# Routing the tokens of a two-layer model inside the attention loops, and inverting softmax sums in a compact form

## What was changed

`route` and `assign` are replaced by `routing`, whose steps are booked in both attention loops for each sequence as soon as that sequence's output is there, through the loop's own PSUM banks. It numbers tokens by rank and (expert, tile) column, which needs no total over the sequences, and sums the columns in a table of 128 x 256. A short `conclude` behind the loop turns that table, brings the columns into the order of the slot tiles with one matmul, and finds each tile's expert. The rows of the normalized tokens, and the copy of the residual, are sent to memory a sequence at a time. The first attention's probabilities get slots for six heads in place of eight, the second's for six key tiles in place of eight, and its buffer of shifts two places in place of three. In the second attention the sums of a unit are taken from two partitions by a transfer into 128 x 8 numbers, inverted there, sent to memory and spread to 64 partitions each by a broadcasting transfer.

```diff
+def routing(nc, ctx, tag, hid, const, w, first_layer, scratch, table, pipe, turned=None, turned_free=None,
+            later=None, later_free=None):
...
+    def take_stats(dve, q, ts):
+        wait_taken(dve, ("O", (q, ts.start // 2)))
+        for t in ts:
+            nc.vector.bn_stats(stats[:, t, :], hid[:, q * T + t, :]).then_inc(s["stats_done"], 1)
+
+    def moments(dve, q):
+        if q:
+            dve.wait_ge(s["rstd_done"], 4 * q)
+        for t in range(T):
+            dve.wait_ge(s["stats_done"], q * T + t + 1)
+            nc.vector.bn_aggr(mv[:, t, :], stats[:, t, :]).then_inc(s["moments_done"], 1)
...
+    def normalize(act, q, ts):
+        act.wait_ge(s["rstd_done"], 4 * (q + 1))
+        if q:
+            wait_filled(act, ("RX", (q - 1, 1)))
+            act.wait_ge(s["sent"], 16 * q)
+        for t in ts:
+            nc.scalar.activation(rows[:, t, 0:DIM], hid[:, q * T + t, :], ACT.Identity, bias=rstd[:, 1, t:t + 1],
+                                 scale=rstd[:, 0, t:t + 1]).then_inc(s["rows_done"], 1)
...
+    def turn(pe, q, half, o):
+        pe.wait_ge(s["rows_done"], T * (q + 1))
+        part = slice(0, CA) if half == 0 else slice(CA, DIM)
+        for t in range(T):
+            ins = nc.tensor.transpose(o[0:part.stop - part.start, t * P:(t + 1) * P], rows[:, t, part],
+                                      const["ident"][:, :])
+        return ins
+
+    def copy_a(act, q):
+        use = ("RX", (q, 0))
+        wait_filled(act, use)
...
+    def gate(pe, q, o):
+        for half in range(2):
+            wait_taken(pe, ("RX", (q, half)))
+        nc.tensor.matmul(o[0:GATE_HID, :], w["gate_a"][:, :], xTa, start=True, stop=False)
+        return nc.tensor.matmul(o[0:GATE_HID, :], w["gate_b"][:, :], xTb, start=False, stop=True)
...
+    def logits(pe, q, o):
+        if first_layer:
+            wait_taken(pe, ("RG", q))
+        else:
+            for half in range(2):
+                wait_taken(pe, ("RX", (q, half)))
+        for t in range(T):
+            tok, lg = slice(t * P, (t + 1) * P), o[:, t * E:(t + 1) * E]
+            if first_layer:
+                ins = nc.tensor.matmul(lg, gT[:, tok], w["gate2"][:, :], start=True, stop=True)
+            else:
+                nc.tensor.matmul(lg, xTa[:, tok], w["router_a"][:, :], start=True, stop=False)
+                ins = nc.tensor.matmul(lg, xTb[:, tok], w["router_b"][:, :], start=False, stop=True)
+        return ins
...
+    def shift(dve, q):
+        use = ("RL", q)
+        wait_filled(dve, use)
+        lg = bank(use)[:, 0:T * E].rearrange("p (t e) -> p t e", t=T)
+        chain(dve, nc.vector.tensor_reduce(top[:, :], lg, AX, ALU.max))
+        nc.vector.tensor_tensor(e[:, :, :], lg, top[:, :].unsqueeze(2).broadcast_to(wide),
+                                ALU.subtract).then_inc(taken(use), 1)
+
+    def exponential(act, q):
+        wait_taken(act, ("RL", q))
+        nc.scalar.activation(e[:, :, :], e[:, :, :], ACT.Exp).then_inc(s["exp_done"], 1)
+
+    def choose(dve, q):
+        dve.wait_ge(s["exp_done"], q + 1)
+        chain(dve, nc.vector.tensor_reduce(norm[:, :], e[:, :, :], AX, ALU.add))
+        chain(dve, nc.vector.reciprocal(norm[:, :], norm[:, :]))
+        chain(dve, nc.vector.tensor_tensor(e[:, :, :], e[:, :, :], norm[:, :].unsqueeze(2).broadcast_to(wide),
+                                           ALU.mult))
+        for t in range(T):
+            ins = nc.vector.max(best[:, t, :], e[:, t, :])
+        chain(dve, ins)
+        for t in range(T):
+            ins = nc.vector.max_index(where[:, t, :], best[:, t, :], e[:, t, :])
+        chain(dve, ins)
+
+    def mark(dve, q):
+        chain(dve, nc.vector.tensor_copy(wheref[:, :, :], where[:, :, :]))
+        if q:
+            wait_filled(dve, ("RC", q - 1))
+        for k in range(2):
+            ins = nc.vector.tensor_tensor(picked[:, k], const["places"][:, 0:1, :].broadcast_to(wide),
+                                          wheref[:, :, k:k + 1].broadcast_to(wide), ALU.is_equal)
+        chain(dve, ins)
+        nc.vector.tensor_tensor(both[:, :, :], picked[:, 0], picked[:, 1], ALU.add).then_inc(s["marked"], 1)
+
+    def weigh(dve, q):
+        chain(dve, nc.vector.tensor_tensor(norm[:, :], best[:, :, 0], best[:, :, 1], ALU.add))
+        if first_layer:
+            chain(dve, nc.vector.tensor_scalar(norm[:, :], norm[:, :], 1e-8, None, ALU.add))
+        chain(dve, nc.vector.reciprocal(norm[:, :], norm[:, :]))
+        dve.wait_ge(s["rows_done"], T * (q + 1))
+        nc.vector.tensor_copy(rows[:, :, DIM], wheref[:, :, 0])
+        nc.vector.tensor_tensor(top[:, :], best[:, :, 0], best[:, :, 1], ALU.subtract)
+        chain(dve, nc.vector.tensor_tensor(rows[:, :, DIM + 1], best[:, :, 1], norm[:, :], ALU.mult))
+        nc.vector.tensor_tensor(rows[:, :, DIM + 2], top[:, :], norm[:, :], ALU.mult).then_inc(s["weighed"], 1)
...
+    def count(pe, q, o):
+        pe.wait_ge(s["marked"], q + 1)
+        marks = both[:, :, :].rearrange("p t e -> p (t e)")
+        nc.tensor.matmul(o[:, 0:T * E], const["before"][:, :], marks, start=True, stop=True)
+        return nc.tensor.matmul(o[:, T * E:2 * T * E], const["ones"][:, :], marks, start=True, stop=True)
+
+    def place(dve, q):
+        use = ("RC", q)
+        wait_filled(dve, use)
+        ahead = bank(use)[:, 0:T * E].rearrange("p (t e) -> p t e", t=T)
+        total = bank(use)[:, T * E:2 * T * E].rearrange("p (t e) -> p t e", t=T)
+        chain(dve, nc.vector.tensor_copy(seen[:, 0, :], seen[:, T, :]))
+        for t in range(T):
+            chain(dve, nc.vector.tensor_tensor(seen[:, t + 1, :], seen[:, t, :], total[:, t, :], ALU.add))
+        nc.vector.tensor_tensor(both[:, :, :], ahead, seen[:, 0:T, :], ALU.add).then_inc(taken(use), 1)
+        wait_taken(dve, use)
+        ins = nc.vector.tensor_tensor(picked[:, :], picked[:, :],
+                                      both[:, :, :].unsqueeze(1).broadcast_to([P, 2, T, E]), ALU.mult)
+        chain(dve, ins)
...
+    def make_ranks(dve, q, k):
+        if k:
+            wait_filled(dve, ("RN", (q, 0)))
+        else:
+            wait_filled(dve, ("RL", q))
+        nc.vector.tensor_tensor(rank_mark[:, :, :], const["iota"][:, 0:P].unsqueeze(1).broadcast_to([P, T, P]),
+                                rank[:, k, :].unsqueeze(2).broadcast_to([P, T, P]), ALU.is_equal
+                                ).then_inc(s["rank_made"], 1)
+
+    def make_columns(dve, q, k):
+        for t in range(T):
+            nc.vector.tensor_scalar(column_mark[:, t, :], const["iota"][:, :], tile[:, k, t:t + 1],
+                                    const["token"][:, t:t + 1], ALU.is_equal, ALU.mult).then_inc(s["column_made"], 1)
+
+    def number(pe, q, k, o):
+        n = 2 * q + k
+        pe.wait_ge(s["rank_made"], n + 1)
+        pe.wait_ge(s["column_made"], T * (n + 1))
+        for t in range(T):
+            ins = nc.tensor.matmul(o[:, 0:2 * P], rank_mark[:, t, :], column_mark[:, t, :], start=(t == 0),
+                                   stop=(t == T - 1))
+        return ins
+
+    def collect(dve, q, k):
+        use = ("RN", (q, k))
+        wait_filled(dve, use)
+        if later_free is not None:
+            later_free(dve, q)
+        got, total = bank(use)[:, 0:2 * P], table["order"][:, :]
+        chain(dve, nc.vector.tensor_scalar(later, got, 0.0, float(q * SEQ), ALU.is_gt, ALU.mult))
+        chain(dve, nc.vector.tensor_tensor(later, got, later, ALU.add))
+        nc.vector.tensor_tensor(total, total, later, ALU.add).then_inc(taken(use), 1)
...
@@ -196,6 +462,13 @@
         book(b + 60, "Y", (q, 1))
         book(b + 63, "O", (q, 0))
         book(b + 65, "O", (q, 1))
+        book(b + 76, "RX", (q, 0))
+        book(b + 77, "RX", (q, 1))
+        book(b + 80, "RG", q)
+        book(b + 84, "RL", q)
+        book(b + 91, "RC", q)
+        book(b + 97, "RN", (q, 0))
+        book(b + 102, "RN", (q, 1))
     BANKS = 3
     order = [use for step in sorted(filled_at) for use in filled_at[step]]
     bank_of = {use: i % BANKS for i, use in enumerate(order)}
...
                         residual(q, k)
                     if (q := seq_at(n, -66)) is not None:
                         moments(q)
-                wait_taken(dve, ("O", (BATCH - 1, 1)))
+                    if (q := seq_at(n, 67)) is not None:
+                        route["take_stats"](dve, q, range(0, 2))
+                    if (q := seq_at(n, 68)) is not None:
+                        route["take_stats"](dve, q, range(2, T))
+                    if (q := seq_at(n, 69)) is not None:
+                        route["moments"](dve, q)
+                    for _, q in uses(n, "RL"):
+                        route["shift"](dve, q)
+                    if (q := seq_at(n, 88)) is not None:
+                        route["choose"](dve, q)
+                    if (q := seq_at(n, 89)) is not None:
+                        route["mark"](dve, q)
+                    if (q := seq_at(n, 90)) is not None:
```

(182 more changed lines are left out.)

485 lines of the change are left out of this document (208 added, 277 removed).

## The program it belongs to

```python
h = embed(x)                                        # (8, 512, 192)
h = h + attention0(layernorm(h))                    # causal, rotary, 12 heads of 16
h = h + experts0(layernorm(h))
h = h + attention1(layernorm(h))                    # 12 heads of 64
h = h + experts1(layernorm(h))

def experts0(x):
    logits = gelu(x @ w1 + b1) @ w2 + b2            # (tokens, 8); experts1: logits = x @ router_w.T
    topv, topi = top_k(softmax(logits), 2)
    weights = topv / sum(topv)
    moe = sum of weights[k] * expert[topi[k]](x)    # each an MLP with gelu
    ...

def attention1(x):
    attn = softmax(q @ k.T * 64 ** -0.5) * head_scale
    return (attn @ v) @ w_out + b_out
```

## Where the time went without the edit

| | before |
|---|---|
| median time | 2276.26 us |
| the profiled execution's own time | 2277.82 us |
| its span | 2276.0 us |
| mean granted TensorE clock | 0.908 |
| PE busy | 1871.2 us (82%) |
| DVE busy | 1352.6 us (59%) |
| ACT busy | 763.1 us (34%) |
| POOL busy | 996.6 us (44%) |

### Its profile

The page is one execution under the profiler, slowest core; times in us unless marked ns, Lnnn a source line. Parts: engine busy times, 40 slices in busy tenths (PEclk is TensorE's granted clock), DMA queues, the critical chain, the costliest instruction groups (busy, mean ns, idle before and its releaser), DMA issues. The chain is left out here.

```text
span 2276.0 us, 32655 instructions
## 1 busy us (share of the span) xinstructions
PE 1871.2 (82%) x10332; PEld 1316.5 (58%) x10332; DVE 1352.6 (59%) x3222; ACT 763.1 (34%) x1465; POOL 996.6 (44%) x744
## 2 busy tenths in 40 slices
PE   0488888896558893799999999999984479999995
PEld 0366666674346683455555655556544367777774
DVE  3455555562365764588888889887663444444442
ACT  0034444453212431354444445444430002222221
POOL 7422222210124343577576675755441044444442
PEclk9889999998657997799999999999996559999998
DMA  3122221221212221000000000000004212222222
GB/s 99 28 57 43 43 43 42 44 44 55 71 57 61 75 91 61 25 4 22 15 8 19 5 22 12 11 1 1 1 1 208 92 33 36 37 39 38 38 38 74
DMA packets 68578, 96.25 MB, mean 42 GB/s; under 512 B 12893, under 2 KB 53250, under 8 KB 67267
## 3 DMA queue, kind: packets, MB, share of 16 engines
q1 hardware_dynamic: 46004, 63.35, 9.7%
q0 software_dynamic: 21648, 30.69, 6.5%
q10 hardware_dynamic: 768, 0.20, 0.0%
HBM read 51.19 MB, written 26.87 MB: 34 GB/s over the span
## 5 line engine op out<-in xcount | busy, mean ns | idle before, releaser
L304 DVE CUSTOM_DVE_ANT_0 a_junk<-a_scores,attn0.causal_wide 128x128 f32<-128x128 f32 (+3 forms) x384 | 180.9, 488 | 192.4 <-PE a_scores L576 191.5
L912 POOL TENSOR_TENSOR c_sums<-c_sums,c_probs 128x1024 f32<-128x1024 f32 x96 | 229.5, 2391 | 118.1 <-ACT c_probs L969 115.8
L969 ACT ACTIVATE c_probs<-c_turned 128x1024 f32<-128x1024 f32 x192 | 197.0, 1026 | 226.1 <-PE c_turned L1112 226.1
L746 DVE TENSOR_REDUCE c_nmax<-c_scores 128x2 f32<-128x1024 f32 x192 | 230.4, 1200 | 68.1 <-PE c_scores L1098 66.4
L428 ACT ACTIVATE a_probs<-a_turned 128x512 f32<-128x512 f32 (+3 forms) x384 | 162.6, 441 | 209.1 <-PE a_turned L590 203.3
L1545 POOL DMA_INDIRECT ffn_acc<-ffn_y,ffn_order x71 | 112.6, 1586 | 195.5 <-ACT ffn_y L1643 189.6
L1536 POOL DMA_INDIRECT ffn_x<-ffn_src,ffn_order x142 | 137.7, 970 | 128.6 <-DVE ffn_weight L1598 85.8
L772 DVE RECIPROCAL c_den<-c_den 128x128 f32<-128x128 f32 x192 | 179.4, 939 | 13.1 <-ACT c_den L1007 12.9
L1136 PE MATMUL c_y_ps<-c_probs,c_v 128*64 128x512 f32 x768 | 183.5, 598 | 0.2 <-ACT c_y L1009 0.2
L912 POOL TENSOR_TENSOR c_sums<-c_probs 128x1024 f32<-128x1024 f32 x48 | 113.9, 2373 | 127.2 <-ACT c_probs L969 127.1
L1577 DVE COPY ffn_mxTa<-ffn_mxT_ps 128x128 f32<-128x128 f32 x142 | 41.2, 290 | 215.1 <-PE ffn_mxT_ps L1664 215.1
(11 more groups left out here) (290 smaller groups left out, 4383.0 us busy)
## 6 DMA issues: line engine op xcount, KB each, us to landing
ffn_y<-ffn_y SPq DMA_DIRECT2D x71, 96.0 KB
ffn_src<-ffn_xn_all SPq DMA_DIRECT2D x16, 392.0 KB, 5.5
a_k_stack<-a_hi SPq DMA_DIRECT2D x48, 128.0 KB, 3.1
a_q_stack<-a_hi SPq DMA_DIRECT2D x96, 64.0 KB, 2.8
ffn1.up<-in_L_up SPq DMA_DIRECT2D x1, 4608.0 KB, 27.8
a_k_stack<-a_lo SPq DMA_DIRECT2D x24, 128.0 KB, 3.1
a_q_stack<-a_lo SPq DMA_DIRECT2D x48, 64.0 KB, 2.2
c_z<-ffn_src SPq DMA_DIRECT2D x8, 384.0 KB, 3.2
```

Source lines behind the costliest of these rows:

```text
L304: nc.vector.tensor_tensor_reduce(junk[:, m % 2, 0:(q + 1) * P], rows_ps[:, m % 2, 0:(q + 1) * P], w["causal_wide"][:, (T - 1 - q) * P:T * ...
L746: nc.vector.tensor_reduce(nmax[:, u % 2, t:t + T + 1:T], rows_ps[:, :, :], AX, ALU.max).then_inc(s["max_done"], 1)
L912: nc.gpsimd.tensor_tensor(total, before, probs[:, u % 2, j, :, :], ALU.add).then_inc(s["summed"], 1)
L969: nc.scalar.activation(probs[:, u % 2, j, :, :], cols_ps[:, :, :], ACT.Exp, scale=D1 ** -0.5).then_inc(s["exp_done"], 1)
```

## A guess before measuring

It took serial routing, where engines wait for each other, and the PE-limited attention loops as the bounds. 2276 - 173 us of routing + 130 us in the loops gave 2233, stated as 2238 us, 8 times in 10 between 2188 and 2285.

## On the chip

The edit cost 5.2% of the run time.

The time rose from 2275.99 us to 2396.05 us (medians of 4 runs each; 2389.75 to 2400.17 after), a ratio of 1.0521 with a 95% interval of 1.0491 to 1.0550. The profiled execution has a span of 2398.3 us.

A forecast was written before the change was run, and what follows sets the result against it.

The forecast's parts named there:

- The serial stages: Routing behind both attentions, 280 us in all: 45 and 62 us left, so about 173 us go.
- the second wait: Routing left behind the second attention: bounded by the weight load, largest transfer 27.8 us, taken as 32 us with barriers.
- VectorE's added work: Routing moved into the attention loops: VectorE gets about 15 us a sequence.
- TensorE's added instructions: Both attention loops: eight transposes 1.8 us, gate, logits, counts and numbering 4.7 us, 6.5 us a sequence in all.
- The stalls: VectorE's chunks and the Gelu's table hold PE another 4 us a sequence in the first attention, 1.5 in the second.
- the four reciprocals: Second attention: 939 ns each for six units, 22.5 us a sequence, go away, so VectorE ends up no fuller.
- The way to the other side: Both attentions: in-order VectorE delays row maxima, PE waits some 12 us a sequence, 2300 us; slower overall had chance 0.17.
- The inversion's transfers: Second attention: they have about three steps of slack and should cost nothing.

## Review

### Why the prediction was wrong

The forecast was 2238 us, 38 us faster; the kernel takes 2396 us, 120 us slower. The main cause of the measured outcome is that the routing, put into the attention loops, makes TensorE, which sets the pace there, stand still for late results of the other engines, and then run at half clock for a while. From its first residual to its last, about seven sequences, the first loop grew from 366.4 to 513.3 us and the second from 646.3 to 783.2 us, 284 us together. Only 75 us of this are the routing's own TensorE instructions (389.7 and 697.5 us with those instructions alone). The other 209 us are more than the 169 us that the removed serial stages gave; they are some 118 us in which TensorE is idle and some 92 us by which its instructions take longer (busy 418.1 of 513.3 and 708.5 of 783.2 us, against 356.1 of 389.7 and 678.9 of 697.5 us with its instructions alone).

**The serial stages: right.** The prediction took 173 us off. From the last residual to the first gather of the expert rows 139.8 us became 55.5 and 148.0 became 63.2, 169 us together. As forecast, the second wait ends with the weights: their transfers are issued at 1948.4 to 1949.8 us, the largest lands after 27.3 us, and the first gather starts at 1980.9 us, though the order is there at 1956.1 us. VectorE's added work was also read well: 15 us a sequence were forecast, and its busy time in the first loop rose from 190.2 to 289.4 us, 14.2 us a sequence.

**TensorE's added instructions: right in sum.** The prediction counted 6.5 us a sequence in each loop, 91 us. Measured alone on constant tiles they cost 3.3 and 7.3 us, 75 us. In the first loop TensorE's busy time rose by 5.1 us a sequence (320.0 to 356.1 us), of which 1.8 us filled time in which it had been idle.

**The stalls: this step failed.** The prediction said that VectorE's pieces and the gate's table "should hold PE another 4 us, in the second 1.5" a sequence. That is 38.5 us over seven sequences. Beyond the matmuls it is 17.7 us a sequence in the first attention (513.3 against 389.7 us) and 12.2 us in the second (783.2 against 697.5 us), 209 us.

In the second attention the reason given was that the four reciprocals go away "so VectorE ends up no fuller". That was true, and did not help: VectorE's busy time between 1200 and 1400 us fell from 171.15 to 144.94 us, and TensorE's wait for it rose. A share says nothing about how late one result is. With GpSimd's additions cut from 1024 to 16 numbers a partition the stage fell by 60.7 us and the granted clock, between 1200 and 1400 us, rose from 0.94 to 1.00. In the changed kernel a VectorE copy of eight numbers a partition that met a GpSimd addition of 2.4 us lasted until that ended, 2.11 us in place of 0.16 us, and so did a comparison of two SBUF operands. The routing is a chain of dozens of small instructions; only some of them met an addition, but the attention's own row maxima and the marks that TensorE waits for stand in the queue behind those. The reciprocals were no such risk; they had run undisturbed at 893 to 954 ns each and TensorE had waited for none. Of the 85.7 us beyond the matmuls the other 25.0 us were not split. With the inversion changed alone the time was 2284.14 us against 2280.45, so by itself this half of the change gained nothing; what it gave beside the routing was not run.

The hint stood in the profile before: VectorE's multiplication of `c_z` by gamma has 949 ns as its shortest time and 2936 ns as its median, with GpSimd adding beside it. Such a spread of one instruction of one shape was here a wait that the idle columns do not show, since it is counted as busy.

```profile
L821 DVE TENSOR_TENSOR c_z<-c_z,attn1.gamma x8: 949/2936/2939, 900.1 to 1493.8; 128x768 f32<-128x768 f32 x8
```

In the changed kernel that multiplication rarely met an addition (median 949 ns). The one that kept meeting them is the addition of `c_z` to `hid`, with a median of 2898 ns before, 2884 ns after, and 948 ns with GpSimd's short additions:

```profile
L1173 DVE TENSOR_TENSOR hid<-c_z,hid x8: 948/2884/2895, 967.1 to 1653.9; 128x768 f32<-128x768 f32 x8
```

```profile
L1174 DVE TENSOR_TENSOR hid<-c_z,hid x8: 947/948/959, 964.7 to 1602.7; 128x768 f32<-128x768 f32 x8
```

The Trainium skill, page "SBUF — State Buffer", section "Who interferes with whom", says that VectorE and GpSimd share a pair of SBUF ports, that a VectorE instruction with two SBUF inputs contends for it with a GpSimd instruction that reads SBUF, as do copies and tensor_scalar in a two-port mode, and that whoever issues first holds the pair for the whole instruction while the other is blocked. The trace agrees: the copy of eight numbers took 2.11 us beside a 2.35 us addition, while the subtraction of `c_k_lo`, which has one input in PSUM, took 681 ns after and 681 ns with the short additions (means between 1150 and 1650 us).

In the first attention GpSimd has no such long instruction. The 147 us are made up so: 23 us the matmuls; 52 us that went when the dependent matmuls were booked later (44 us) and VectorE's work was also cut small (8 us, down to 461.6 us); 41 us VectorE's routing instructions, in small pieces and with TensorE waiting for them only where it fills a bank again (430.3 against 389.7 us); 20 us ScalarE's (409.8 against 389.7 us); and about 11 us not assigned, if the parts add up. Small delays were not free either: the scores have two banks, a delayed row maximum holds the next score a little, and with VectorE's routing instructions these waits of TensorE rose from 7.0 us in 22 to 22.9 us in 49. Neither the smaller buffer (366.8 us alone) nor the table loads (1.0 us without them) had a part.

**The clock was left out.** The mean granted clock between 200 and 540 us fell from 0.94 to 0.84, and in the second attention between 1200 and 1400 us from 1.00 to 0.94; TensorE then works at 1.2 GHz in place of 2.4 for part of the time. Short gaps were enough for it: with VectorE's work in small pieces the clock fell from 1.00 to 0.50 at 412 us, where TensorE's gaps since 408 us had been 1.31 us and less (busy 1.23, 1.06 and 1.48 of 2 us each). In the first attention TensorE was idle for about 13.6 us of a sequence's 73.3 after (busy 407.46 of the 500 us from 200 to 700) and 4.8 us of 55.7 with the matmuls alone (busy 338.43 of the 370 us from 200 to 570). That is 8.8 of the 17.6 us by which a sequence is longer; the rest is instructions taking longer. A stretch of the second attention shows it: at 1325 us TensorE is idle for 4.2 us, the granted clock falls from 1.00 to 0.50 (1.2 GHz), and eight matmuls of the values then take 3.68 us; six microseconds later, at 1.00, eight of the same shape take 1.89 us. The page "TensorE: Matmul & The Clock Gate" of the Trainium skill, section "What's actually happening", describes a gate that halves this clock unless activity holds it open; these numbers agree.

**The way to the other side was named, and priced too low.** It said that VectorE, in order, would delay the row maxima and make TensorE wait some 12 us a sequence in each attention, 2300 us. That is a part of the mechanism; results of the routing that TensorE waits for directly were not named, nor were GpSimd's additions. The 12 us are below the 17.7 us of the first attention; that they meet the 12.2 us of the second is luck, since most of those went with GpSimd's long additions. The sum beside them does not come out: with the 6.5 us of matmuls, 14 times 18.5 us on 2276 - 173 us make 2362 us. Even the 2300 us lay outside the stated range, which ended at 2285 us. The inversion's transfers, said to cost nothing, cost 4.4 us at most when tried without the routing.

### What to carry to other kernels

Work moved off a serial stage into a loop is free only for the engine that has slack and only if the loop's pacing engine never waits on it: book the consumer several steps behind the producer, and price each idle gap of TensorE with the clock that it loses. Look again at what the moved work then meets: here later bookings took 44.2 us from the first loop and added 21.7 us to the second. Before adding a chain of small VectorE instructions to a stage, look at the minimum, median and maximum of the VectorE instructions already there: where one shape spreads, each link of the chain that meets GpSimd's instruction can last until that ends. A lower busy share of an engine that TensorE doesn't wait for gains nothing, as the inversion showed.

### What the runs showed of the hardware

- A VectorE copy of 128x8 numbers and tensor_scalar instructions of 128x8 took 2.1 to 2.3 us beside a GpSimd addition of 128x1024 numbers, 161 to 172 ns otherwise. That instructions of so few numbers are held as long as large ones was not expected.
- Booking the same VectorE work elsewhere made the second loop 21.7 us longer (804.9 against 783.2 us), though the waits at the counts had gone. Just before the longest of the new waits two of its small instructions met GpSimd's additions (2.31 and 2.24 us); that this is behind all of the 21.7 us was not shown.
- ScalarE's two table loads of 1.28 us a sequence made TensorE wait 8 us more in the first loop, and their removal shortened it by 1.0 us (461.6 to 460.6 us).
- After TensorE had stood idle for 4.2 us, eight matmuls took 3.68 us at a granted clock of 0.50, and eight of the same shape 1.89 us at 1.00 six microseconds later. Over both loops about 92 of the 209 us beyond the matmuls were slower instructions and 118 us idle time.
- The clock also fell without a long standstill. With VectorE's work in small pieces, TensorE's longest gap between 408 and 414 us was 1.31 us (between two scores), and the granted clock went from 1.00 to 0.50 (columns: TensorE busy first, clock third from the end):

```profile
408.00:410.00 2.00, 1.23 (x10) 0.97 (x8) 1.80 (x8) 1.59 (x5) 0.85 (x3) 1.00 0.27 60
410.00:412.00 2.00, 1.06 (x7) 0.90 (x7) 1.93 (x9) 0.36 (x2) 1.46 (x3) 0.99 0.74 173
412.00:414.00 2.00, 1.48 (x7) 1.35 (x6) 1.00 (x4) 1.18 (x3) 0.00 (x0) 0.50 0.43 98
```
